# First attention of a two-layer kernel: padded TensorE tiles, batches 2 and 3 of the queries made inside the loop, shifts sent per head group, roundings on GpSimd

### Which function is being tuned?

```python
q = query.reshape(N, -1, HEADS, HEAD_DIM)
v, k, q = (_feature_map(x, fm_w, fm_b) for x in (v, k, q))
scores = jnp.einsum('nqhd,nkhd->nhqk', q, k) / jnp.sqrt(jnp.float32(EMBED))
attn = jax.nn.softmax(scores, axis=-1)
out = jnp.einsum('nhql,nlhd->nqhd', attn, v)
return out.reshape(N, S, HEADS * EXP_DIM) @ fc_w.T + fc_b
```

### What does the change do?

1. Scores use all 32 rows of a head's part and 128 columns of `kst`; `kst` gets 51 zero columns behind it, and the unused rows of qs and kst become zero (exp of `UNUSED`). Values use 128 rows: the rows of `Vx` and `ex` behind the 77 keys are cleared once, by Pool (Vx, half of ex) and DVE (rows 64 to 127 of the other half).
2. Before the loop only batches 0 and 1 of the queries are made. Batch b + 2 is made in the loop: layernorm apply at g = 1, transposes of xn at g = 2 (bank 5), `queries` at the head of g = 3, before the scores, with ACT's exps two groups at a time (128x1024); the last stats go behind step 0. `turn_keys` of later batches moves into g = 3 as well.
3. Batch 0's maxima are turned, copied (`mT0`) and sent per head group (`turn_max0`); jobs 14 and 15 run in step 0.
4. Pool rounds the queries (`round_queries`) instead of DVE; the rounding of batch 3 stands in Pool's queue ahead of the selGt and mask work. Batch 0's keys are spread per group.
5. Seven fill matmuls at the start of TensorE's queue, a few between the first pieces; those among the maxima jobs and the 14 before the loop go. `keys` uses banks 3 to 6.

```diff
 SCALE = float(D) ** -0.5
+UNUSED = -1.0e4
 
...
         l0 = ExitStack()
         qs = sb("qs", [P, NB, NG, SEQ], at=l0)
         qh = sb("qh", [P, 2, NG, SEQ], F32R, at=l0)
-        kst = sb("kst", [P, NG, NB * KEYS], at=l0)
+        kst = sb("kst", [P, NG, NB * KEYS + P - KEYS], at=l0)
         kb = sb("kb", [P, NB, NG, GK], F32R, at=l0)
-        Vx = sb("Vx", [KEYS, NB, NG * P], at=l0)
-        ex = sb("ex", [KEYS, RING, 2, SEQ], at=l0)
+        Vx = sb("Vx", [P, NB, NG * P], at=l0)
+        ex = sb("ex", [P, RING, 2, SEQ], at=l0)
         oT = sb("oT", [P, 2, SEQ], at=l0)
         ctxT = sb("ctxT", [P, NB * KEYS], at=l0)
         pack0 = sb("pack0", [P, P + 2 + GH], at=l0)
...
-            for b in range(NB):
-                sp.wait_ge(act_mT, b + 1)
+            for g in range(NG):
+                sp.wait_ge(act_mT, g + 1)
+                sp.dma_start(qs[FD:P:R, 0, g, :], mT0[:, g, :]).then_inc(shifted[0][g], 16)
+            for b in range(1, NB):
+                sp.wait_ge(act_mT, NG + b)
                 for g in range(NG):
...
-                g.tensor_tensor(kb[:, b, :, :].bitcast(F32R).rearrange("p g (j k) -> p g j k", j=GH),
-                                wide(kst[:, :, b * KEYS:(b + 1) * KEYS].unsqueeze(2), P, NG, GH, KEYS),
-                                wide(maskJ[:, :].unsqueeze(1).unsqueeze(3), P, NG, GH, KEYS), ALU.mult).then_inc(pool_kb, 1)
+            g.memset(Vx[:, :, :], 0.0)
+            g.memset(kst[:, :, NB * KEYS:], 0.0).then_inc(pool_zero, 1)
+
+            def spread_keys(b, g0, g1):
+                n = g1 - g0
+                g.tensor_tensor(kb[:, b, g0:g1, :].bitcast(F32R).rearrange("p g (j k) -> p g j k", j=GH),
+                                wide(kst[:, g0:g1, b * KEYS:(b + 1) * KEYS].unsqueeze(2), P, n, GH, KEYS),
+                                wide(maskJ[:, :].unsqueeze(1).unsqueeze(3), P, n, GH, KEYS), ALU.mult).then_inc(pool_kb, 1)
+
+            def round_queries(b, q):
+                if b >= 2:
+                    g.wait_ge(pe_max, HEADS * (b - 1))
+                g.wait_ge(act_qs, NG * b + q + 1)
+                g.tensor_copy(qh[:, b % 2, q, :], qs[:, b, q, :]).then_inc(pool_qh, 1)
 
             layernorm_rstd(0, 0)
             layernorm_rstd(0, 1)
             g.wait_ge(act_kst, NG)
-            spread_keys(0)
+            for q in range(NG):
+                spread_keys(0, q, q + 1)
+                round_queries(0, q)
             layernorm_rstd(0, 2)
+            spread_keys(1, 0, NG)
+            for q in range(NG):
+                round_queries(1, q)
+            g.memset(ex[:, RING // 2:, :, :], 0.0).then_inc(pool_zero, 1)
             layernorm_rstd(0, 3)
-            g.wait_ge(dve_xn, NB * NI)
-            for b in range(1, NB):
-                spread_keys(b)
+            spread_keys(2, 0, NG)
+            for q in range(NG):
+                round_queries(2, q)
+            spread_keys(3, 0, NG)
             add_bias(0)
             ordered(g.iota(iota8[:, :, :], pattern=[[0, NT], [-1, E0]], base=E0, channel_multiplier=0,
                            allow_small_or_imprecise_dtypes=True))
+            for q in range(NG):
+                round_queries(3, q)
...
                 v.wait_ge(dve_x, b + 1)
                 layernorm_stats(b)
 
+            v.memset(ex[P // 2:P, 0:RING // 2, :, :], 0.0).then_inc(dve_zero, 1)
             v.wait_ge(ld_l0, 16)
             v.tensor_tensor(bz[:, :], fmb, sgn, ALU.mult).then_inc(dve_bz, 1)
-            def round_queries(b):
-                for g in range(NG):
-                    v.wait_ge(act_qs, NG * b + g + 1)
-                    v.tensor_copy(qh[:, b % 2, g, :], qs[:, b, g, :]).then_inc(dve_qh, 1)
-
-            for b in range(2):
-                v.wait_ge(ld_x[b], 32 if b == 0 else 16)
-                layernorm_stats(b)
+            v.wait_ge(ld_x[0], 32)
+            layernorm_stats(0)
             layernorm_apply(0, 0)
-            for b in range(2, NB):
+            for b in range(1, 3):
                 v.wait_ge(ld_x[b], 16)
                 layernorm_stats(b)
             layernorm_apply(0, 1)
-            round_queries(0)
-            for n in range(0, 6):
+            for n in range(HEADS):
                 max_of(0, n)
-            layernorm_apply(0, 2)
-            for n in range(6, 11):
-                max_of(0, n)
-            layernorm_apply(0, 3)
-            for n in range(11, HEADS):
-                max_of(0, n)
-            round_queries(1)
 
             for G in range(STEPS + 2):
...
                         max_of(b + 1, n)
-                if g == NI - 1 and b + 2 < NB:
-                    round_queries(b + 2)
+                if G == 0:
+                    v.wait_ge(ld_x[NB - 1], 16)
+                    layernorm_stats(NB - 1)
+                if g == 1 and b + 2 < NB:
+                    layernorm_apply(0, b + 2)
                 if b == NB - 1:
                     fold(g)
...
+            for g in range(NG):
+                queries(0, g, 1)
+            copy_xT(0, 1, bank[6])
+            copy_mT0(0)
+            queries(1, 0, 2)
+            copy_mT0(1)
+            queries(1, 2, 2)
+            s.wait_ge(pool_zero, 1)
+            copy_vx(0)
+            copy_mT0(2)
+            s.wait_ge(dve_zero, 1)
 
             def gate_exp(part, t0, t1):
                 s.wait_ge(pe_lg, part + 1)
...
 
             for G in range(STEPS + 1):
                 b, g = divmod(G, NG)
+                turned = g == NG - 1 and b + 2 < NB
+                if turned:
+                    queries(b + 2, 0, 2)
+                    queries(b + 2, 2, 2)
+                    copy_oT(G - 1)
+                    copy_vx(b + 1)
                 if G < STEPS:
                     for h in range(2):
                         p = 2 * G + h
+                        if p == RING // 2:
+                            s.wait_ge(pool_zero, 2)
                         s.wait_ge(pe_sc, p + 1)
                         if p >= RING:
                             s.wait_ge(pe_av, (p - RING) // 2 + 1)
-                        s.activation(ex[:, p % RING, :, :], ps[0:KEYS, 2 * h:2 * h + 2, :], ACT.Exp, scale=SCALE).then_inc(act_ex, 1)
-                if G >= 1:
+                        s.activation(ex[0:KEYS, p % RING, :, :], ps[0:KEYS, 2 * h:2 * h + 2, :], ACT.Exp, scale=SCALE).then_inc(act_ex, 1)
+                if G == 0:
+                    copy_mT0(NG - 1)
+                if G >= 1 and not turned:
                     copy_oT(G - 1)
                 if g == 2 and b + 1 < NB:
                     copy_mT(b + 1)
+                if g == 2 and b + 2 < NB:
+                    copy_xT(0, b + 2, bank[5])
+                if g == 3 and b == NB - 2:
+                    copy_vx(NB - 1)
                 if 1 <= b < NB and g >= 2:
                     copy_onT(b - 1, g - 2)
...
                 for g in range(NG):
-                    ins = pe.transpose(bank[6][0:KEYS, g * P:(g + 1) * P], kst[:, g, b * KEYS:(b + 1) * KEYS], ident[:, :])
+                    ins = pe.transpose(bank[6 if b == 0 else 5][0:KEYS, g * P:(g + 1) * P],
+                                       kst[:, g, b * KEYS:(b + 1) * KEYS], ident[:, :])
                 ins.then_inc(pe_vt, 1)
 
             def queries(b):
                 pe.wait_ge(xT_ready, b + 1)
-                if b >= 1:
-                    pe.wait_ge(act_qs, NG * b)
-                spread(xnT[:, b, :], slice(0, SEQ), SEQ).then_inc(pe_z, 1)
+                if b == 1:
+                    pe.wait_ge(act_qs, NG)
+                elif b >= 2:
+                    pe.wait_ge(act_ex, 2 * (NG * (b - 2) + 3))
+                spread(xnT[:, b, :], slice(0, SEQ), SEQ, 0).then_inc(pe_z, 1)
 
             def fill(n):
...
                 k = HEADS * b + n
-                if n == 0:
-                    pe.wait_ge(pool_kb, b + 1)
-                if n == 0 and b >= 1:
-                    pe.wait_ge(act_mT, b)
+                if b == 0 and i == 0:
+                    pe.wait_ge(pool_kb, g + 1)
+                elif n == 0:
+                    pe.wait_ge(pool_kb, NG + b)
+                if n == 0 and b >= 2:
+                    pe.wait_ge(act_mT, NG + b - 1)
+                if n == 1 and b >= 2:
+                    pe.wait_ge(act_vx, b)
                 if i == 0:
-                    pe.wait_ge(dve_qh, NG * b + g + 1)
+                    pe.wait_ge(pool_qh, NG * b + g + 1)
                 if k >= 2:
...
                 pe.wait_ge(shifted[b % 2][g], 16 * (b // 2 + 1))
-                if G >= 1:
+                if G == 0:
+                    pe.wait_ge(act_qs, NG * 2)
+                elif g == NG - 1 and b + 2 < NB:
+                    pe.wait_ge(act_qs, NG * (b + 3))
+                else:
                     pe.wait_ge(act_ex, 2 * G)
-                else:
-                    pe.wait_ge(act_qs, NG * NB)
                 for j in range(GH):
-                    rows = slice(R * j, R * j + FD + 1)
```

(70 more changed lines are left out.)

62 lines of the change are left out of this document (35 added, 27 removed).

### Where does the old version spend its time?

One profiled execution on the slowest core, in us unless ns is written; L12 is line 12 of the kernel. 1 busy time (PEld: TensorE's weight loads), 2 busy tenths in 40 slices (PEclk: granted clock), 3 DMA queues, 4 the chain that ended last, 5 costly groups with the idle time before them and its releaser, 6 DMA issues.

```text
span 445.4 us, 6298 instructions
## 1 busy us (share of the span) xinstructions
PE 358.9 (81%) x1976; PEld 239.1 (54%) x1977; DVE 234.0 (53%) x721; ACT 162.9 (37%) x258; POOL 148.5 (33%) x174
## 2 busy tenths in 40 slices
PE   3899899988889666699999697414999999999930
PEld 2443333334335343254668686412788888888830
DVE  5784333145214657636325979587355554545516
ACT  4564343432445413232112464120244444444414
POOL 5289600001001210501103312335466666666420
PEclk9996555556558989759999789555799999999985
DMA  6200000000000000700000453100111111112126
GB/s 212 68 2 2 1 4 1 3 0 1 3 1 1 1 0 6 208 1 0 1 1 19 123 151 110 47 2 12 29 49 49 41 47 47 47 41 47 32 65 242
DMA packets 17015, 19.14 MB, mean 43 GB/s; under 512 B 2280, under 2 KB 11968, under 8 KB 16992
## 3 DMA queue, kind: packets, MB, share of 16 engines
q1 hardware_dynamic: 14496, 13.73, 9.8%
q0 software_dynamic: 2496, 5.12, 4.3%
HBM read 14.05 MB, written 4.65 MB: 42 GB/s over the span
## 4 chain that ended last, share of the span: by engine, by line
PE 68%; DVE 21%; DMA 3%; issue 3%; ACT 3%; POOL 1%; SPq 1%; DVEq 0%; POOLq 0%; ACTq 0%
PE ps L1050 55%; PE ps L1490 4%; DVE xn L487 3%; PE ps L1143 3%; DVE stats L475 2%; DVE mx L532 2%; DMA dnT<-y_dram 2%; DVE uplo L707 1%; PE ps L1150 1%; DVE on L544 1%; PE ps L1055 1%; PE ps L1465 1%; DVE x L716 1%; PE ps L1366 1%; DMA x<-in_x_dram 1%
## 5 line engine op out<-in xcount | busy, mean ns | idle before, releaser
L338 POOL TENSOR_SCALAR rstd<-mv 128x4 f32<-128x4 f32 x16 | 4.1, 257 | 193.6 <-DVE mv L478 193.6
L440 POOL DMA_INDIRECT y_dram<-yb,dst_row x39 | 38.4, 984 | 33.4 <-DVE yb L849 33.4
L434 POOL DMA_INDIRECT xg<-xn_dram,src_row x39 | 37.9, 972 | 16.9 <-PE ps L1465 9.4
L939 ACT ACTIVATE ex<-ps 77x1024 f32<-77x1024 f32 x32 | 30.9, 1014 | 33.1 <-PE ps L1050 33.1
L1050 PE MATMUL ps<-dnT,hhT 128*128 x312 | 41.4, 275 | 0.6 <-DVE yb L849 0.6
L1018 ACT ACTIVATE gl<-ps 128x512 f32<-128x512 f32 x39 | 23.3, 597 | 47.4 <-PE ps L1050 47.4
L1050 PEld LDWEIGHTS ps<-dnT,hhT 128*128 128x128 f32 x312 | 37.8, 191 | 4.1 <-issue 0.8
L532 DVE TENSOR_REDUCE mx<-ps 128x4 f32<-128x308 f32 x64 | 28.1, 473 | 21.7 <-PE ps L1050 21.1
L1050 PE MATMUL ps<-uphi,xghi 128*128 x78 | 35.3, 452 | 0.8 <-DVE xghi L835 0.6
L1024 ACT ACTIVATE hhT<-ps 128x512 f32<-128x512 f32 x39 | 23.3, 598 | 31.3 <-PE ps L1490 31.3
L1050 PE MATMUL ps<-kb,qh 128*128 128x308 f32 x64 | 28.2, 506 | 7.1 <-DVE mx L532 6.9
(11 more groups left out here) (207 smaller groups left out, 683.5 us busy)
## 6 DMA issues: line engine op xcount, KB each, us to landing
upn<-in_L_ffn_gate_up_w_dram SPq DMA_DIRECT2D x8, 512.0 KB, 4.3
dnn<-in_L_ffn_down_w_dram SPq DMA_DIRECT2D x8, 256.0 KB, 4.6
dnT<-y_dram SPq DMA_DIRECT2D x4, 512.0 KB, 6.1
xn_dram<-xn SPq DMA_DIRECT2D x4, 256.0 KB, 2.4
out_dram<-x SPq DMA_DIRECT2D x4, 256.0 KB, 2.3
x<-in_x_dram SPq DMA_DIRECT2D x3, 256.0 KB, 3.9
xg<-xn_dram,src_row POOLq DMA_INDIRECT x39, 2.6
y_dram<-yb,dst_row POOLq DMA_INDIRECT x39, 2.3
```

What stands on the lines that cost most here:

```text
L434: g.indirect_dma_start(xg[:, k % XR, :], None, xn_dram, bass.IndirectOffsetOnAxis(ap=src_row[:, k:k + 1], axis=0)).then_inc(gathered[k % X ...
L440: g.indirect_dma_start(y_dram, bass.IndirectOffsetOnAxis(ap=dst_row[:, k:k + 1], axis=0), yb[:, k % 2, :], None).then_inc(scattered[k % 2] ...
L939: s.activation(ex[:, p % RING, :, :], ps[0:KEYS, 2 * h:2 * h + 2, :], ACT.Exp, scale=SCALE).then_inc(act_ex, 1)
```

### What were the times without the change?

| | us |
|---|---|
| median of 3 runs | 447.83 (444.09 to 448.19) |
| the profiled execution | 447.54, its span 445.4 |
| mean granted TensorE clock | 0.803 |
| first scores start (step 0) | 34.76 |
| scores of step 13 start | 137.28 |

### What happened to the run time?

The kernel now needs 4.3% less time.

The kernel after the change takes 428.78 us (median; 425.05 to 434.49) against 447.16 (444.09 to 448.19) in the runs beside it: a ratio of 0.957 with a 95% interval of 0.949 to 0.966, 4.3% faster. 416 was predicted, with a range of 404 to 437. The profiled execution took 428.13, its span is 426.0. Single executions of one kernel lie up to 9 us apart, at different granted clocks, so the span of one profile can stand some us from its kernel's median.

The account below looks back on a forecast made before the run. The first attention's loop was taken as bound by TensorE at half clock (1.2 GHz). Step 13 starting 33.9 us earlier, less 2.2 us for a clock fall, gave 447.5 - 33.9 + 2.2 = 415.8, say 416; range 404 to 437.

Parts of the forecast that it names:

- (a): Loop's scores and values: zero rows cost TensorE nothing, clears are hidden, and steps run as at 137 to 152 us.
- (b): Ahead of the loop: first scores start at about 20.5 us (19 to 23) instead of 34.76, gain 14.3.
- (c): Loop, steps 0 to 12 at full clock: 82.9 us against 102.5 before; step 13 starts 33.9 us earlier.
- (d): End of step 9: DVE waits for Pool's late rstd, 0 to 6 us, 2.5 taken; a clock fall adds 2.2.
- (e): Head, port pair shared by DVE and Pool: exposed applies and stats cost 0 to 4 us, 1 taken.
- (f): Head, batch 0's four shifts sent per head group from 16 us: need 3 us at most and have 4.
- Behind step 16 nothing is changed: After the loop: no change behind step 16, so the sum holds no gain or loss there.
- A: Loop clock mostly held: 416 us, own range 404 to 428; chance 0.64.
- B: Loop clock held in part, 12 us up to all of the loop's 19.6 us gain lost: 428 to 436; chance 0.18.
- C: Padding does nothing, loop clock stays low; head gains 14.3 us, step 0 and moved work cost 13: 446; chance 0.12.
- D: Slower: turned steps 3 and 7 at half clock cost 10 us each, ports and Pool's casts included: 456; chance 0.06.

Follow-up runs that it names:

- pad_only: The kernel before with nothing but the padding added, its own head and order kept: 420.57 us, ratio 0.934.
- turn_fill: The kernel after with eight fill matmuls behind the scores of steps 3 and 7: 422.92 us, ratio 0.943.
- bias_late: The kernel after with Pool's add_bias(1) and add_bias(2) held until DVE has applied its layernorm pieces: 417.02 us, ratio 0.931.
- pool_order: The kernel after with Pool's round_queries(3) moved behind the selGt, b2 and mask work: 434.18 us, ratio 0.959.
- pool2_bias: The kernel after with Pool's selGt and b2 work ahead of round_queries(3), the mask conversion behind it, and add_bias held back: 419.25 us, ratio 0.947.
- small_both: The kernel after with the score and value tiles of before, its schedule kept: 440.71 us, ratio 0.984.

### Why was the prediction right or wrong?

**(a) Padding costs nothing and holds the clock: right.** Four scores with zero rows take 1.14 us (1.10 before), values 1.06 as before. The clears lie in idle time in this kernel; in pad_only the one of `ex` did not, and the head is 1.5 us longer there. Timeline of all engines of the kernel after, from the start to the first scores:

```profile
1.28 1.76 DVE L617 MEMSET ex<- 64x2048 f32 x1 [1.28 <-PEq L1648]
...
2.18 1.80 POOL L363 MEMSET Vx<- 128x2048 f32 x1
...
10.54 2.43 DVE L512 TENSOR_SCALAR xn<-x,mv,rstd 128x128 f32<-128x128 f32 x4 [0.30 <-POOL rstd L345]
11.06 0.61 POOL L376 CAST qh<-qs 128x512 fp32r<-128x512 f32 x1
...
13.75 1.84 DVE L557 TENSOR_REDUCE mx<-ps 128x4 f32<-128x308 f32 x4 [0.78 <-PE ps L1092]
...
21.42 1.14 PE L1092 MATMUL ps<-qs,kst 32*128 32x512 f32 x8
```

That the small tiles are the cause in the loop was right as well; which of them was not asked in the prediction, and my first answer to it (the scores) was wrong.

**(b) Head: right.** 21.42 for 20.5. The first reduction came 0.85 late (12.9 forecast), since DVE's four pieces took 2.43 us beside Pool's spreading. Pool's cast takes 0.61, where 0.9 was taken and 0.6 was the lower bound.

**(c) Steps at full clock: nearly all right.** Forecast and measured: step 0 5.0 / 5.5, 1 4.8 / 4.2, 2 + 3 15.35 / 14.9, 6 + 7 15.9 / 14.8, 8 7.3 / 7.4, 9 4.6 / 4.9, 10 10.3 / 9.9, 11 3.9 / 4.1, 12 6.3 / 6.5. Only steps 4 and 5 are far off: 5.3 and 4.1 forecast, 7.3 and 7.3 measured, 5.2 us in sum. That is one low stretch of 13.4 us behind the turned step 3. The sum held 2.2 us for one fall of one step, meant for the wait at step 9; a fall behind a turned step, lasting two, was in no term. The clock's term was mis-sized, and turn_fill beside bias_late shows that it was the clock.

**(d) Pool late: right.** Timeline of the kernel after, steps 9 and 10:

```profile
89.05 1.05 POOL L345 TENSOR_TENSOR rstd<-rstd,neghalf 128x4 f32<-128x4 f32 x1
90.13 1.11 DVE L512 TENSOR_SCALAR xn<-x,mv,rstd 128x128 f32<-128x128 f32 x4 [1.18 <-POOL rstd L345]
91.68 0.40 PE L1092 MATMUL ps<-kb,qh 128*128 128x308 f32 x1 [2.21 <-DVE mx L557]
92.02 1.93 PE L1092 MATMUL ps<-ex,Vx 128*32 128x512 f32 x8
```

The wait shows where it was put, the end of step 9; DVE lost 1.18 us and TensorE 2.21 (2.5 taken), and then the clock fell, from 92.2 to 95.3. pool_order and pool2_bias, whose step 10 takes 7.3 us, give the price of wait and fall: 2.6 us. The sum had 4.7 for the two, 2.5 in step 10 and 2.2 for the clock, so the place and the kind were right and the size too large.

**(e), (f): right.** The ports cost DVE about 1.3 us in the head (1 taken); the shifts held nothing up: scores(0) starts right behind the turned maxima of group 2, which TensorE begins at 20.89 us.

**"Behind step 16 nothing is changed": true of the code, wrong of the time, and the largest part of the miss.** The sum took the time behind the loop as a constant. The span behind step 13 grew by 9.8 us. By the profile, what came out 12.3 us longer than forecast is 0.9 (head) + 3.8 (steps, steps 4 and 5 being 5.2 of it and the others -1.4) + 9.8 (behind) - 2.2 (allowed for). No instruction was added there, and the same ones ran at the low clock for longer. TensorE's timeline of the kernel after, the experts' product in the feed-forward:

```profile
170.28 2.08 PE L1092 MATMUL ps<-pack,hg 128*128 128x128 f32 x8
```

and of the kernel before:

```profile
199.19 1.16 PE L1050 MATMUL ps<-pack,hg 128*128 128x128 f32 x8
```

The low stretch here is 27.4 us, and before it was 13.5:

```profile
184.70:198.20 13.50, 12.98 (x34) 6.65 (x35) 4.07 (x8) 5.44 (x7) 0.38 (x1) 0.50 0.09 27
```

The kernel before had the same locked layernorm ahead of it; its cost was in the traces, but I took it as a constant. The low clock behind it came at two lengths, the short one wherever the scores' tiles are small, so in the kernel before; why is open. The measured 428.78 lies just outside A's own range (404 to 428). Of the rivals B (428 to 436) holds it, but not the place: the loop held its clock for about four fifths of its length, and most of the loss lay outside it. C and D fell with the window's 0.90 and with small_both, which is C's schedule at the small tiles: 440.7 where C had 446.

**What the sum could not show.** Each part of the schedule was priced against the kernel before, whose steps run at half clock. Against pad_only its terms come to nothing: the head gives 14.3 us, and the loop's 82.9 us stand against pad_only's measured 67.8, 15.1 more. The padding is the whole gain, and pad_only measured 5 us less than the kernel after.

### What carries over to other kernels?

Where an engine's clock is low although it is nine tenths busy, try first the cheapest way to fill the array (zero rows in the contraction of the tiles that run most often), one kind of tile at a time and alone, look at the clock in the whole span and not only where the tiles are, and price every other edit against the kernel with the clock held. Work moved out of a head into a loop pays only if the steps that take it have idle engines beside it; a step that is one chain through two engines costs its length and then the clock behind it. Look for the slow DVE piece beside a long Pool instruction, and move the Pool instruction: two one-line waits took away 7.0 us of DVE's time here and measured 8.8 and 10.4. Then look where the moved instruction lands; in pool_order and pool2_bias it met the next layernorm.
